# A transformer block on eight cores: new order of all calls, query weights loaded in two halves, key weights on a second queue

### Which function is being tuned?

```python
# x: (16, 256, 128); ctx: (16, 64, 128); everything is float32
xn = layernorm(x) * gamma
q, k, v = xn @ w_q, *split(xn @ w_kv)          # 16 heads of 64 each
k, v = concat(null_k, k), concat(null_v, v)    # 2 learned keys and values per head
q, k = l2norm(q) * q_scale, l2norm(k) * k_scale
sim  = q @ k.T * 8 - slope[h] * distance, causal mask
x = layernorm(x + softmax(sim) @ v @ w_out)
x = layernorm(x + cross_attention(x, ctx))     # 16 heads of 8, 64 keys
x = layernorm(x + (x @ W1.T + b1) @ W2.T + b2) # one pair of weights per core, no activation
```

### Which lines change?

The query weights come as two transfers of 512 columns, each with a semaphore of its own. The key weights move from SyncE's queue, where they were third, to ScalarE's, behind gamma and the identity, whose order is swapped. The blocks of batch 0 are renumbered: four query blocks, then four key blocks. The order of calls on TensorE, VectorE, ScalarE and GpSimd, the PSUM banks and the engine of many copies and squares are dealt anew. The calls of `keep_warm` go from 79 matmuls to 54. The arithmetic stays. The diff is cut to its core; what is left out is more of the same reordering.

```diff
@@ BANK and the lists that deal work to engines @@
-    'qk': (1, 2, 3, 4, 5, 6, 7, 1, 2, 3, 1, 0, 3, 4, 2, 6),
...
+    'qk': (1, 2, 3, 4, 5, 6, 7, 0, 2, 5, 7, 0, 6, 5, 1, 2),
...
-QK_DVE = (4, 15)
-QKT_DVE = (1, 3, 5, 8, 9, 10, 13)
-V_DVE = (0, 5)
-PT_DVE = (1, 10, 11, 13, 14, 20, 23)
-AOT_DVE = (0, 1)
-XPT_DVE = (0, 1, 2)
-SQ_POOL = (1, 2, 3, 5, 9, 12, 13)
+QK_DVE = (2, 7, 10, 14, 15)
+QKT_DVE = (0, 4, 11)
+V_DVE = (0, 1, 7)
+PT_DVE = (0, 1, 2, 5, 13, 17, 18, 19, 20, 22)
+AOT_DVE = (0, 6)
+XPT_DVE = (0, 1)
+SQ_POOL = (0, 1, 2, 10, 11, 15)
@@ qk_item @@
 def qk_item(n, t, g, k):
-    return 2 * (2 * (NT * n + t) + g) + k
+    return 4 * k + (2 * t + g if k else 2 * g + t) if n == 0 else 2 * (2 * (NT * n + t) + g) + k
@@ SyncE @@
         @block.sync
         def _(sp):
             sp.dma_start(xin[:, 0:NT, :], x_dram[:, 0:NT]).then_inc(xin_loaded[0], 16)
-            sp.dma_start(wqk[:, 0:HD], w_q).then_inc(wq_loaded, 16)
-            sp.dma_start(wqk[:, HD:2 * HD], w_kv[:, 0:HD]).then_inc(wk_loaded, 16)
+            for g in range(2):
+                sp.dma_start(wqk[:, 512 * g:512 * (g + 1)], w_q[:, 512 * g:512 * (g + 1)]).then_inc(wq_loaded[g], 16)
             sp.dma_start(nkrow[:, 0:DH], nk).then_inc(n_loaded, 16)
@@ TensorE, project_qk @@
             def project_qk(n, t, g, k):
                 i = qk_item(n, t, g, k)
                 pe.wait_ge(xnT_copied, n + 1)
-                if n == 0 and t == 0:
-                    pe.wait_ge(wk_loaded if k else wq_loaded, 16)
+                if n == 0:
+                    pe.wait_ge(wk_loaded if k else wq_loaded[g], 16)
@@ TensorE, order @@
             for _ in range(WARM_UP):
                 pe.matmul(ps[7][:], warm[:, 0:P], warm[:], start=True, stop=True)
             x_turn(0)
-            keep_warm(5, 1)
+            keep_warm(4, 1)
             project_qk(0, 0, 0, 0)
-            keep_warm(2, 2)
+            project_qk(0, 1, 0, 0)
+            project_qk(0, 0, 1, 0)
+            project_qk(0, 1, 1, 0)
             project_qk(0, 0, 0, 1)
-            project_qk(0, 0, 1, 0)
             project_qk(0, 0, 1, 1)
-            project_qk(0, 1, 0, 0)
             project_qk(0, 1, 0, 1)
-            project_qk(0, 1, 1, 0)
+            project_qk(0, 1, 1, 1)
+            keep_warm(8, 1)
             turn_null_keys()
-            project_qk(0, 1, 1, 1)
+            turn_qk(0, 0, 0, 0)
+            context_kv()
             merged_nulls()
-            turn_qk(0, 0, 0, 0)
-            keep_warm(3, 4)
-            turn_qk(0, 0, 0, 1)
-            keep_warm(8, 6)
+            merge_ffn()
+            keep_warm(5, 7)
             x_turn(1)
+            turn_qk(0, 1, 0, 0)
             project_nulls(0)
-            context_kv()
             project_qk(1, 0, 0, 0)
             project_qk(1, 0, 0, 1)
+            keep_warm(4, 6)
+            turn_ffn()
+            project_nulls(1)
             turn_qk(0, 0, 1, 0)
+            bias_of_values()
+            turn_qk(0, 1, 1, 0)
+            turn_qk(0, 0, 0, 1)
+            project_qk(1, 0, 1, 0)
             scores(0, 0)
-            project_nulls(1)
-            merge_ffn()
-            bias_of_values()
-            project_qk(1, 0, 1, 0)
             project_qk(1, 0, 1, 1)
             project_qk(1, 1, 0, 0)
             project_qk(1, 1, 0, 1)
-            keep_warm(7, 2)
-            turn_ffn()
-            turn_qk(0, 0, 1, 1)
-            turn_qk(0, 1, 0, 0)
-            turn_qk(0, 1, 0, 1)
-            scores(0, 1)
             project_qk(1, 1, 1, 0)
             project_qk(1, 1, 1, 1)
+            turn_qk(0, 0, 1, 1)
+            turn_qk(0, 1, 0, 1)
+            keep_warm(2, 0)
+            scores(0, 1)
+            turn_probs(0, 0)
+            turn_qk(0, 1, 1, 1)
...
-            keep_warm(4, 2)
+            keep_warm(3, 5)
             cross_scores(2)
-            keep_warm(3, 0)
...
-            keep_warm(2, 5)
             weigh_cross_values(2)
             turn_cross_probs(3, 0)
-            keep_warm(2, 0)
             turn_cross_probs(3, 1)
             weigh_cross_values(3)
             merge_cross_heads(1)
             merge_cross_heads(2)
-            keep_warm(9, 7)
+            keep_warm(8, 3)
             merge_cross_heads(3)
             r2_turn(1)
-            keep_warm(6, 3)
+            keep_warm(5, 2)
             r2_turn(2)
             r2_turn(3)
             feed_forward(1)
-            keep_warm(11, 2)
+            keep_warm(5, 5)
             feed_forward(2)
             feed_forward(3)
@@ VectorE, order @@
-            clear_nkT()
             set_warm()
             shape_sums()
             ln1_begin(0)
+            clear_nkT()
             set_eps()
             scale_xnT(0)
             ln1_end(0)
+            copy_qk(0, 0, 1, 0)
+            sum_squares(0, 0, 0, 0)
+            sum_squares(0, 1, 0, 0)
+            sum_squares(0, 0, 1, 0)
+            sum_squares(0, 1, 1, 0)
+            sum_squares(0, 0, 0, 1)
+            sum_squares(0, 0, 1, 1)
             null_squares()
...
@@ ScalarE @@
             steps = Steps(act_step)
+            act.dma_start(gam[:], gamma).then_inc(gam_loaded, 16)
             act.dma_start(ident[:], ident_in).then_inc(ident_loaded, 16)
-            act.dma_start(gam[:], gamma).then_inc(gam_loaded, 16)
+            act.dma_start(wqk[:, HD:2 * HD], w_kv[:, 0:HD]).then_inc(wk_loaded, 16)
             act.preload_act_table_set("natural_log_exp_and_others")
...
             ln_seed('ln1', 0, 2)
             copy_qk(0, 0, 0, 0)
-            square_qk(0, 0, 0, 0)
+            copy_qk(0, 1, 0, 0)
+            copy_qk(0, 1, 1, 0)
+            square_qk(0, 1, 1, 0)
             copy_qk(0, 0, 0, 1)
-            copy_qk(0, 0, 1, 0)
+            square_qk(0, 0, 0, 1)
             copy_qk(0, 0, 1, 1)
-            null_keys_seed()
+            square_qk(0, 0, 1, 1)
             qk_seed(0, 0, 0)
...
@@ GpSimd, order @@
             scale_slopes(0)
-            square_qk(0, 0, 0, 1)
+            square_qk(0, 0, 0, 0)
+            square_qk(0, 1, 0, 0)
             square_qk(0, 0, 1, 0)
             floor_squares(0, 0, 0)
-            square_qk(0, 0, 1, 1)
+            floor_squares(0, 0, 1)
             norms(0, 0, 0)
-            floor_squares(0, 0, 1)
+            floor_squares(0, 1, 0)
             norm_qk(0, 0, 0, 0)
+            norms(0, 0, 1)
+            floor_squares(0, 1, 1)
+            norms(0, 1, 0)
+            norm_qk(0, 1, 0, 0)
+            norm_qk(0, 0, 1, 0)
+            norms(0, 1, 1)
+            norm_qk(0, 1, 1, 0)
...
```

More of the change, by code:

```diff
@@ L49 @@
 BANK = {
-    'nkT': (0,),
-    'wn': (2,),
+    'nkT': (1,),
+    'wn': (5,),
     'nullv': (6,),
[L53 to L58, removed]
-    'qk': (1, 2, 3, 4, 5, 6, 7, 1, 2, 3, 1, 0, 3, 4, 2, 6),
-    'null': (0, 2),
-    'v': (1, 7, 3, 4, 5, 2, 7, 0),
-    'qkT': (3, 4, 1, 6, 1, 7, 4, 5, 4, 7, 1, 2, 3, 4, 4, 0),
[8 rows of a table removed]
[L71 to L76, removed]
-}
-QK_DVE = (4, 15)
-QKT_DVE = (1, 3, 5, 8, 9, 10, 13)
-V_DVE = (0, 5)
-PT_DVE = (1, 10, 11, 13, 14, 20, 23)
-AOT_DVE = (0, 1)
-XPT_DVE = (0, 1, 2)
-SQ_POOL = (1, 2, 3, 5, 9, 12, 13)
+    'kx': (3,),
+    'vx': (4,),
+    'bo2': (0,),
+    'w12raw': (6,),
+    'w12': (6,),
+    'xnT': (0, 7),
+    'qk': (1, 2, 3, 4, 5, 6, 7, 0, 2, 5, 7, 0, 6, 5, 1, 2),
+    'null': (1, 7),
+    'v': (6, 0, 5, 4, 7, 0, 3, 4),
+    'qkT': (2, 0, 1, 2, 5, 3, 4, 4, 1, 6, 0, 2, 1, 5, 4, 3),
[8 rows of a table added]
+    'xpT': (0, 1, 2, 1, 7, 5, 4, 7),
+    'xpv': (0, 0, 6, 5),
+    'xsum': (1, 3, 2, 1),
+    'y2': (3, 4, 0, 3),
+    'r2T': (4, 7, 2, 6),
+    'h2': (1, 1, 5, 4),
+}
+QK_DVE = (2, 7, 10, 14, 15)
[5 more added lines that the diff above has]
+SQ_POOL = (0, 1, 2, 10, 11, 15)
 WARM_UP = 8
@@ L247, in program @@
         lv, sd, nw, rs, hv = ({n: ln_small[:, len(LN) * q + k, :] for k, n in enumerate(LN)} for q in range(5))
-        wq_loaded = sem("wq_loaded")
+        wq_loaded = [sem(f"wq{g}_loaded") for g in range(2)]
         wk_loaded = sem("wk_loaded")
@@ L723, in _ @@
             scores(1, 3)
-            weigh_values(0, 0)
-            weigh_values(0, 1)
+            project_v(1, 1, 1)
+            turn_probs(0, 1)
             turn_probs(0, 2)
             turn_probs(0, 3)
-            keep_warm(2, 6)
+            weigh_values(0, 1)
             weigh_values(0, 2)
+            weigh_values(0, 3)
             join_heads(0, 0)
-            weigh_values(0, 3)
             turn_qk(1, 0, 0, 0)
@@ L741, in _ @@
             join_heads(0, 1)
-            turn_qk(1, 1, 1, 0)
+            turn_probs(1, 0)
+            turn_probs(1, 1)
             turn_qk(1, 1, 1, 1)
-            keep_warm(6, 6)
+            turn_nulls(1)
+            turn_probs(1, 2)
             scores(2, 2)
@@ L777, in _ @@
             weigh_values(1, 7)
+            weigh_cross_values(0)
+            join_heads(1, 1)
             weigh_values(2, 0)
-            join_heads(1, 1)
             weigh_values(2, 1)
@@ L782, in _ @@
             weigh_values(2, 3)
-            weigh_cross_values(0)
```

(193 more changed lines are left out.)

80 lines of the change are left out of this document (28 added, 52 removed), and 16 rows, old and new, of the table BANK.

### Where does the old version spend its time?

One profiled execution on the slowest core, in us unless ns is written; L12 is line 12 of the kernel. 1 busy time (PEld: TensorE's weight loads), 2 busy tenths in 40 slices (PEclk: granted clock), 3 DMA queues, 4 the chain that ended last, 5 costly groups with the idle time before them and its releaser, 6 DMA issues.

```text
span 131.9 us, 3152 instructions; the slowest of 8 cores (129.7 to 131.9 us)
## 1 busy us (share of the span) xinstructions
PE 117.0 (89%) x966; PEld 84.5 (64%) x966; DVE 92.8 (70%) x335; ACT 86.0 (65%) x277; POOL 69.0 (52%) x149
## 2 busy tenths in 40 slices
PE   5857989999999999999999999999998999889700
PEld 2212438858484467879789769988687985568500
DVE  2513287597847977989598999374686659698883
ACT  3103555575999999899498986998476532762530
POOL 4020578467998989888949995891600011000000
PEclk9975798699999999999999999999999999999985
DMA  2688934200000000000000000000000000000002
GB/s 60 164 150 290 375 88 94 73 2 7 2 0 0 0 0 5 0 0 0 7 2 2 5 0 0 5 0 0 0 7 0 20 0 5 2 5 0 0 0 60
DMA packets 5936, 4.72 MB, mean 36 GB/s; under 512 B 1952, under 2 KB 5280, under 8 KB 5920
## 3 DMA queue, kind: packets, MB, share of 16 engines
q1 hardware_dynamic: 5632, 4.46, 12.2%
q10 hardware_dynamic: 288, 0.07, 0.2%
HBM read 4.26 MB, written 0.26 MB: 34 GB/s over the span
## 4 chain that ended last, share of the span: by engine, by line
PE 51%; DVE 18%; ACT 10%; issue 7%; DMA 7%; POOL 4%; SPq 1%; DVEq 0%; ACTq 0%; POOLq 0%
PE ps L567 8%; PE ps L540 7%; DMA wqk<-w_kv 7%; PE ps L493 6%; PE ps L581 6%; PE ps L551 4%; PE ps L520 4%; PE ps L608 3%; PE ps L663 3%; ACT pr L1376 2%; DVE xmax L1078 2%; DVE xrden L1091 2%; DVE ln_st L855 2%; POOL pr L1659 2%; ACT front L1376 1%
## 5 line engine op out<-in xcount | busy, mean ns | idle before, releaser
L1376 ACT ACTIVATE pr<-pr,nmin 128x130 f32<-128x130 f32 (+1 forms) x48 | 20.4, 434 | 0.0
L493 PE MATMUL ps<-wqk,xnT 128*128 128x512 f32 x32 | 17.8, 696 | 2.5 <-DMA wqk<-w_q 1.6
L1659 POOL TENSOR_TENSOR pr<-pr,rden 128x512 f32<-128x512 f32 x16 | 16.2, 1042 | 0.9 <-DVE rden L1042 0.9
L1595 POOL TENSOR_TENSOR front<-front,rn 128x512 f32<-128x512 f32 x16 | 16.5, 1053 | 0.2
L1035 DVE CUSTOM_DVE_ANT_0 pr<-ps,dist,nullmin 128x128 f32<-128x128 f32 (+1 forms) x48 | 15.7, 391 | 0.5 <-PE ps L540 0.5
L997 DVE TENSOR_REDUCE ssq<-sq 128x8 f32<-128x512 f32 x16 | 10.3, 676 | 4.6 <-ACT sq L1341 2.5
L1335 ACT ACTIVATE front<-ps 128x512 f32<-128x512 f32 x14 | 8.1, 593 | 7.8 <-PE ps L493 7.8
L567 PE MATMUL ps<-pT,val 128*64 128x128 f32 x192 | 13.0, 278 | 0.2
L663 PE MATMUL ps<-warm 128*128 128x256 bf16 x79 | 12.6, 292 | 0.1
L493 PEld LDWEIGHTS ps<-wqk,xnT 128*128 128x128 f32 x32 | 6.4, 216 | 9.5 <-issue 9.3
L567 PEld LDWEIGHTS ps<-pT,val 128*64 128x64 f32 x192 | 10.3, 136 | 2.9 <-issue 2.1
(11 more groups left out here) (158 smaller groups left out, 262.2 us busy)
## 6 DMA issues: line engine op xcount, KB each, us to landing
wqk<-w_q SPq DMA_DIRECT2D x1, 512.0 KB, 6.7
wqk<-w_kv SPq DMA_DIRECT2D x1, 512.0 KB, 9.4
pr<-wqT SPq DMA_DIRECT2D x1, 512.0 KB, 6.1
wv<-w_kv SPq DMA_DIRECT2D x1, 512.0 KB, 6.7
wo<-wout SPq DMA_DIRECT2D x1, 512.0 KB, 5.7
xp<-w1b SPq DMA_DIRECT2D x1, 258.0 KB, 3.4
xin<-x SPq DMA_DIRECT2D x2, 128.0 KB, 4.5
xp<-w2T SPq DMA_DIRECT2D x1, 256.0 KB, 3.5
```

The lines of the kernel that those rows point to most:

```text
L493: pe.matmul(bank("qk", i)[:], xnT[n][:, P * t:P * (t + 1)], wqk[:, HD * k + 512 * g:HD * k + 512 * (g + 1)], start=True, stop=True).then_i ...
L1376: act.activation(pr[u][:, h, :], pr[u][:, h, :], ACT.Exp, bias=nmin[:, u, h:h + 1], scale=-1.0, accum_out=den[:, u, h:h + 1]).then_inc(exp ...
L1595: pool.tensor_tensor(v, v, rn[:, NT * n + t, g, HG * k:HG * (k + 1)].unsqueeze(2).broadcast_to([P, HG, DH]), ALU.mult).then_inc(qk_normed, 1)
L1659: pool.tensor_tensor(v, v, rden[:, u, hs].unsqueeze(2).broadcast_to([P, heads, P * (t + 1)]), ALU.mult).then_inc(probs_normed, 1)
```

### How fast was the old version?

| | before |
|---|---|
| measured, two runs | 134.02 and 138.46 us (median 136.24) |
| profiled execution, its own time | 133.75 us |
| span of its slowest core | 131.9 us (cores: 129.7 to 131.9) |
| busy: TensorE / VectorE / ScalarE / GpSimd | 117.0 / 92.8 / 86.0 / 69.0 us |
| granted TensorE clock, mean of that core | 0.945 |

### What did the forecast say?

Weights were taken to bound the kernel until 11.1 us, then a TensorE hardly ever idle. Gains of 0.9 + 0.9 + 0.7 = 2.5 us, less about 0.5 for waits, gave 134.0 - 2.0 = 132.0 us, between 128.5 and 136.0.

### Did it help?

Slower: a run takes 5.4% more time than it did.

The changed kernel takes 1.054 times the time of the kernel before, 95% interval 1.049 to 1.059 (median 141.38 us of 11 runs, 140.72 to 150.64; before 138.43 of 10, 133.42 to 146.37). Where runs are compared, the figure is the mean span over cores, and each kernel is set against the kernel before on the same chip. By that measure the change costs 6.1 us: 136.96 us (88 cores) against 130.85 (8 cores of one execution). The slowest core, which the metric takes, loses about 7 us: it took 140.7 to 141.9 us, against 133.4 to 134.2.

The account below looks back on a forecast made before the run.

Parts of the forecast that it names:

- the second queue would not bring the bytes sooner: Weight loads at the start: both queues share the engines; first query half lands near 8 us, the rest near 11.
- one more block ahead of the key weights: Before the key weights land: two query blocks with copies and squares done instead of one, gaining 0.9 us.
- a higher clock: Blocks behind the key-weight wait: half of a 2 us low-clock excess may return if TensorE's work is closer together, 0.9 us.
- seven warm matmuls fewer in the full stretch: Where TensorE is hardly ever idle: about seven of the 25 dropped warm matmuls stood there, saving 0.7 us.
- 0.5 us would be given back to waits of the new lists: In the full stretch, ScalarE and GpSimd have no slack either, so new waits cost about 0.5 us.
- The way to the other side: Clock at 1.2 GHz early in the scores, or mid-kernel list waits: either costs 4 us, ending at 138; slower 0.12.

### Why was the prediction wrong?

The change made the kernel 5.4% slower; forecast was 132.0 us, in a range up to 136.0, with a chance of 0.12 for slower. The main cause is the new order of the calls in the first 57 us, not the loads: with the old loads under the new order the kernel was 6.0 us slower than before, with the new loads under the old order 0.2 us. In that order TensorE runs out of real work when batch 0 is projected. It stands 3.8 us (none in that place before) until the null keys are normed, and works on at half clock behind that: by the granted clock 5.2 us are lost up to the scores of unit 1, against 1.0 before. That the loss lies there is read from the timelines of all eight cores; which single moves of the order cause it is shown only in part, as no repair gave back more than 1.1 us.

What keeps the null keys late is their place in VectorE's and ScalarE's lists. Their data lay ready at 12.3 us; VectorE took up their squares at 20.4 us, behind a copy (for which it stood idle 4.7 us) and six sums, and their norm behind a seventh sum, which waited for a square on ScalarE (changed kernel, core 1):

```profile
15.38 0.69 DVE L988 COPY front<-ps 128x512 f32<-128x512 f32 x1 [4.66 <-PE ps L494]
...
20.43 0.20 DVE L890 TENSOR_TENSOR nksq<-nkrow 32x64 f32<-32x64 f32 x1
...
20.83 0.63 ACT L1340 ACTIVATE sq<-front 128x512 f32<-128x512 f32 x1
...
21.49 0.69 DVE L993 TENSOR_REDUCE ssq<-sq 128x8 f32<-128x512 f32 x1 [0.30 <-ACT sq L1340]
...
24.03 0.18 DVE L910 COPY nkrow<-nkrow 32x64 f32<-32x64 f32 x1
```

In the kernel before, the squares of the null keys were taken up at 11.8 us, ahead of all sums. The first normed block of the changed kernel was hardly earlier than its null keys, at 23.7 us on that core (22.64 plus 1.04 us of GpSimd), because all query blocks go ahead of the key blocks and a norm needs both. The Trainium skill says in "Perfetto Trace Analysis", under "Tensor Engine Instruction (MATMUL, LD_WEIGHTS)", that VectorE, ScalarE and GpSimd are strict first-in, first-out; the trace agrees: the four short operations on the squares of the null keys, 0.8 us in all, waited 8 us behind that copy and those sums.

Point by point:

- That the second queue would not bring the bytes sooner: right. The new loads alone cost +0.2 us, and on the second queue the key weights landed at 11.7 us, against 11.1. The Trainium skill says in "DMA: Bandwidth & Descriptors", "Issuing engines are not separate DMA queues", that transfers started by different engines run on the same DMA engines and interleave; the trace agrees, by those two landings. What the prediction left out is the identity, which TensorE needs first: put behind gamma it landed 4.9 to 7.5 us after its issue instead of 2.1 to 3.2, and the first projection began 1.35 us later in the mean. Put in front again it made no difference to the end that the noise lets one see.
- That one more block ahead of the key weights and a higher clock would give 0.9 and 0.9 us: near in size, partly by luck. Batch 0 was projected 2.0 us earlier. That is a start 1.35 us later, which was not foreseen, and a stretch of projections 3.4 us shorter (8.6 us for 11.9), of which 1.2 us is clock (2.1 us lost before, 1.0 after). The gain comes with the order too: with the old loads under the new order the projections ended at 16.9 us, with the new loads under the old order at 18.7.
- That seven warm matmuls fewer in the full stretch would give 0.7 us: not seen. (The price of 0.11 us each came from 1.17 us for eleven, where the timeline has 1.36, or 0.12 each; the sum hardly changes.) From the scores of unit 1 to the end it took 82.4 us instead of 81.6, also 82.4 us with the old loads under the new order, and 81.3 with the new loads under the old order. So this 0.8 us belongs to the order as well; no run isolates what in it.
- That 0.5 us would be given back to waits of the new lists: this is the step that failed. Between the last projection of batch 0 and the first turn of a normed block 3.25 us more passed than before, and 4.29 us more from there to the first scores of unit 1. The prediction counted what could be done before the key weights land, and did not follow the lists to the next thing that TensorE needs, the null keys and the first normed pair. The diff showed the null keys late: the squares of the null keys moved from ahead of all sums to behind six.
- The way to the other side, the clock falling for some 8 us at the start of the scores or lists waiting on each other, 4 us: both happened, together and earlier, at 20 to 40 us, and the chance of 0.12 was too low.

How the cause was narrowed matters for the size of its parts. A stretch of 4.2 us put into the kernel before at the same place, filled with warm matmuls, cost 2.8 us: the lost time is priced one for one, less 1.5 us that came back behind it, 1.0 of them by a better clock. The other way round, little came back: filling the gap of the changed kernel with 28 more warm matmuls gave 0.6 us, within the noise, although its clock rose to 0.967, as before; moving the null product into the gap gave 1.0 us; the first norm earlier besides, 1.1 us. Beginning batch 1 earlier and norming three blocks earlier made it worse by 1.6 and 2.2 us. So idle time and low clock show where the 6 us lie, but they stand in for each other: take one away and TensorE waits for the next late result. One of these the traces name: the product of the feed-forward weights, which the new order moved ahead of batch 1. With the gap filled, TensorE stood 0.7 to 2.4 us on five of eight cores until the transfers for it had landed; with three blocks normed earlier, 1.1 to 1.7 us on seven of eight until VectorE had centred it. No run put it back alone, so what it costs, and with it most of the 5 us that no single move returned, stays open.

### What carries over to other kernels?

When a change deals the lists of all engines anew, find for each stretch the first result that TensorE cannot go on without, and follow that result's inputs through every in-order list; count what stands ahead of it there. Filling a wait at one place (three blocks normed in GpSimd's idle time) is worth nothing if it stands in front of what is needed next, and a single move seldom repairs an order, since the wait passes to the next engine. When work moves forward in a list, see that the transfers it needs move with it: here the feed-forward weights were wanted earlier and still came last. Judge a new order by landmarks that every core shows (last projection, first turn, first scores) before judging it by busy shares: TensorE looked 9 tenths busy through the 16 us (24 to 40) in which its clock was 0.60 and 0.73.

### What did the runs show of the hardware?

- A VectorE operation on 32x1 elements took 1.04 us when it began together with a GpSimd operation on 128x512, and 0.15 us when it did not (in the run that moved the null product). The kernel before has such a pair as well: 1.03 us for a 32x1 product beside a 128x512 square. In the changed kernel it lies on the chain of the null keys, where it can have cost at most 0.5 us, as the first normed block was ready only 0.5 us before them. First the pair, then the same operation alone:

```profile
22.64 1.04 POOL L1593 TENSOR_TENSOR front<-front,rn 128x512 f32<-128x512 f32 x1
22.64 1.04 DVE L905 SCALAR_TENSOR_TENSOR nkst<-nkst 32x1 f32<-32x1 f32 x1
```

```profile
13.92 0.15 DVE L905 SCALAR_TENSOR_TENSOR nkst<-nkst 32x1 f32<-32x1 f32 x1
```

- Behind 3.8 us of idle time the granted clock stood at 0.54 over the next 11 us of uninterrupted matmuls, small ones at that (new order with the old loads, core 6), while in the kernel before 4.4 us of warm matmuls put into the same place kept it at 1.00 in the 11 us behind. Idle time is not the only thing that goes ahead of such a fall: in the kernel before, without those, the clock was 0.73 in 20 to 24 us although TensorE was busy for all 4.00 us (core 6), behind the null product's 16 matmuls of 128x4.
- Between the cores of one execution the start of the first projection differs by 1.6 us before and 2.7 us after (6.60 to 8.22, 7.46 to 10.17), and it follows the landing of the first transfers; the stretch behind 57 us does not differ by more than 0.1 us.
